# More idle bf16 products on TensorE, in groups behind steps of VectorE

### What does this kernel compute?

```python
x = x + deformable_conv(group_norm(x))        # depthwise 3x3, LayerNorm, gelu -> offsets, masks; 9 bilinear taps in 16 groups
x = linear_attention(x)                       # softplus(Q), softplus(K)
t = to_tokens(x)                              # 512 tokens x 128 channels
t = t + additive_attention(layer_norm(t))     # tanh(q_i + k_j + b), exp, weighted mean
t = t + product_key_experts(layer_norm(t))    # 8 heads, top 16 of 64 keys twice, top 16 of the sums, gelu
t = t + nonlocal_attention(layer_norm(t))     # batch-norm over all tokens, relu, theta/phi/g, softmax
t = t + mixture_of_experts(layer_norm(t))     # 16 experts, top 6, capacity; 2 shared
x = from_tokens(t)
```

### What does the change do?

More idle products, in eight places of TensorE's program. Some groups stand behind waits for a count of VectorE's steps: `conv_ready` (convolution), `winw_ready` (window weights), `ln_eps` (norm statistics), and in the peer stage, ahead of the last tile's transpose, `candq_ready`, `top2_ready` and `crec_ready`. Other engines' programs are the same.

```diff
             pe.wait_ge(s["idle_ready"], 1)
-
+            stay_busy(10, 7)
             pe.wait_ge(s["first_in"], 16)
             pe.wait_ge(s["gn_stats"], 1)
             mm(bank(0)[:, 0:2 * NB], wt("first", "gmat"), gst[:].rearrange("q a n -> q (a n)")).then_inc(s["gn_group"], 1)
 
+            stay_busy(8, 7)
             pe.wait_ge(s["gn_ready"], NB)
...
+            for k in range(8, K2 * NB, 2):
+                pe.wait_ge(s["conv_ready"], k)
+                stay_busy(3, 7)
             pe.wait_ge(s["conv_ready"], K2 * NB)
...
-            stay_busy(4, 7)
+            stay_busy(6, 7)
             transposed(0, (7, 7))
-            stay_busy(2, 6)
+            stay_busy(4, 6)
...
                 if b == 1:
+                    for k in range(2, K2 * len(DVE_SUMS), 2):
+                        pe.wait_ge(s["winw_ready"], k)
+                        stay_busy(2, 6)
                     pe.wait_ge(s["far_ready"], 1)
+                    stay_busy(2, 6)
...
-            stay_busy(12, 4)
+            stay_busy(11, 4)
+            pe.wait_ge(s["ln_eps"], NB + 1)
+            stay_busy(4, 4)
             transposed(1, (4, 3))
...
                 else:
+                    pe.wait_ge(s["candq_ready"], t)
+                    stay_busy(8, 4)
+                    pe.wait_ge(s["top2_ready"], t + 1)
+                    stay_busy(6, 4)
+                    pe.wait_ge(s["crec_ready"], t + 1)
+                    stay_busy(8, 4)
                     pe.wait_ge(s["pw_last"], 1)
                     last = nc.tensor.transpose(out, pw_sum[:], ident)
...
-            stay_busy(4, 4)
+            stay_busy(7, 4)
             transposed(3, (4, 3))
-            stay_busy(8, 0)
+            stay_busy(16, 0)
```

### What did one profiled run look like?

The page is one execution under the profiler, slowest core; times in us unless marked ns, Lnnn a source line. Parts: engine busy times, 40 slices in busy tenths (PEclk is TensorE's granted clock), DMA queues, the critical chain, the costliest instruction groups (busy, mean ns, idle before and its releaser), DMA issues.

```text
span 220.6 us, 2698 instructions
## 1 busy us (share of the span) xinstructions
PE 155.7 (71%) x773; PEld 94.0 (43%) x773; DVE 165.7 (75%) x780; ACT 65.0 (29%) x111; POOL 72.7 (33%) x115
## 2 busy tenths in 40 slices
PE   0489979918998986585750480502577999999994
PEld 0145665918996443123320220502463476533331
DVE  1695389996894465999699999999987467667352
ACT  0092483100000452979530084110200250532210
POOL 7202018947578202453105261634632002000000
PEclk9999995995999998579996597555557599999999
DMA  6910000000000000000000000000000000000001
GB/s 209 424 58 0 0 0 4 0 0 0 0 3 0 1 3 0 0 1 4 1 0 0 1 0 0 1 0 1 0 0 3 0 0 1 0 3 0 0 0 48
DMA packets 1281, 4.25 MB, mean 19 GB/s; under 512 B 113, under 2 KB 881, under 8 KB 1010
## 3 DMA queue, kind: packets, MB, share of 16 engines
q1 hardware_dynamic: 1120, 3.90, 4.5%
q10 hardware_dynamic: 146, 0.17, 0.3%
HBM read 3.81 MB, written 0.26 MB: 18 GB/s over the span
## 4 chain that ended last, share of the span: by engine, by line
DVE 55%; PE 32%; ACT 3%; issue 3%; POOL 3%; DMA 2%; POOLq 0%; DVEq 0%; ACTq 0%
PE ps L1110 29%; DVE simr L746 6%; DVE arena L721 6%; DVE wprod L647 5%; DVE conv_sb L752 4%; DVE conv_sb L743 4%; DVE candr L765 3%; DVE conv_sb L598 3%; DVE arena L302 3%; DVE ytaps L628 2%; DVE arena L777 2%; DVE win_w L314 2%; DVE arena L768 2%; DVE arena L762 2%; DMA x_sb<-x 2%
## 5 line engine op out<-in xcount | busy, mean ns | idle before, releaser
L1110 PE MATMUL ps<-w_first,arena 128*50 128x128 f32 x48 | 10.9, 422 | 21.6 <-POOL arena L433 21.6
L358 POOL TENSOR_TENSOR rstd<-veps,neg_half 128x2 f32<-128x2 f32 x10 | 7.1, 715 | 52.2 <-DVE veps L477 52.2
L1110 PE MATMUL ps<-arena,w_first 128*32 128x256 f32 (+1 forms) x164 | 16.8, 435 | 6.2 <-ACT arena L1024 6.2
L1110 PE MATMUL ps<-idle_work 128*128 128x512 bf16 (+1 forms) x61 | 19.5, 460 | 0.0
L1110 PEld LDWEIGHTS ps<-w_first,arena 128*50 128x50 f32 x48 | 9.5, 205 | 23.3 <-issue 13.5
L1110 PE MATMUL ps<-xlT,w_moe 128*128 128x512 f32 x36 | 18.7, 620 | 0.0
L647 DVE TENSOR_TENSOR wprod<-ps,win_w 128x640 f32<-128x640 f32 x20 | 15.6, 819 | 2.9 <-PE ps L1110 2.8
L721 DVE TENSOR_SCALAR arena<-qrep,kcol 128x256 f32<-128x256 f32 x49 | 15.3, 387 | 2.3 <-ACT kcol L1005 2.1
L368 POOL TENSOR_TENSOR wprod<-wprod 128x256 f32<-128x256 f32 x20 | 14.1, 726 | 8.9 <-DVE wprod L647 8.9
L1110 PE MATMUL ps<-w_first,wprod 128*128 128x128 f32 x100 | 15.2, 307 | 2.1 <-POOL wprod L368 2.1
L1110 PEld LDWEIGHTS ps<-arena,w_first 128*32 128x32 f32 (+1 forms) x164 | 10.0, 150 | 13.6 <-ACT arena L1024 10.4
(11 more groups left out here) (240 smaller groups left out, 341.1 us busy)
## 6 DMA issues: line engine op xcount, KB each, us to landing
w_moe<-pack_moe SPq DMA_DIRECT2D x1, 1728.0 KB, 10.4
w_peer<-pack_peer SPq DMA_DIRECT2D x1, 1057.5 KB, 6.7
w_conv<-pack_conv SPq DMA_DIRECT2D x1, 280.0 KB, 4.0
x_sb<-x SPq DMA_DIRECT2D x1, 256.0 KB, 3.6
out<-out_sb SPq DMA_DIRECT2D x1, 256.0 KB, 2.2
w_mid<-pack_mid SPq DMA_DIRECT2D x1, 232.0 KB, 4.1
w_first<-pack_first ACTq DMA_DIRECT2D x1, 167.0 KB, 3.5
rows<-row ACTq DMA_DIRECT2D x1, 2.8 KB
```

The source lines that it names most:

```text
L1110: return nc.tensor.matmul(out, lhsT, rhs, start=start, stop=stop)
```

### How fast was the old version?

| What | Value |
|---|---|
| Time, median of 3 | 220.12 us |
| Span of the profiled execution | 220.6 us |
| TensorE busy | 155.7 us (71%) |
| VectorE busy | 165.7 us (75%) |
| Chain that ended last | VectorE 55%, TensorE 32%, ScalarE 3%, GpSimd 3% |

### What was expected?

Chains of VectorE steps set the end; TensorE costs time only where VectorE waits, at a clock-dependent price. Terms -2.5 - 2.6 - 0.4 + 4.7 - 1.1 = -1.9 us gave 218.2 us, range 215.7 to 221.0.

### Faster or slower?

The edit cost 0.57% of the run time.

Over 20 runs of each kernel the changed one took 222.85 us and the one before 221.53 us: a ratio of 1.0057, 95% interval 1.0036 to 1.0079. The kernel is slower by a little over half a per cent. The kernel before scatters by itself, from 219.89 to 222.63 us in these runs.

A forecast was written before the change was run, and what follows sets the result against it.

The forecast's parts named there:

- block of idle products: Ahead of the last peer tile's transpose: 22 idle products run at once, about 5 us, making it some 4.7 us late.
- the start: First statistics to mask softmax maximum: a raised clock speeds transposes, biases, idle products and mask products, gaining 2.5 us.
- the window batches: Two images and two window sums at half rate hold VectorE up once; kept warm, they gain about 2.6 us.
- the queries: Queries behind the second layer norm: a gain of 0.4 us.
- strongest way to slower: Biases drop the clock, fifteen idle products delay first layer norm: start loses 2 us, 222.7 us; over 1% slower: 0.16.
- The tanh stage: From ScalarE's copy of the keys to the divisor ending the stage's first half: forecast difference 0.
- theta and phi: Products behind the last peer tile's idle products: the warm clock gives back about 1.1 us of their 2.41 us.

### Why was the prediction wrong?

Forecast was a gain of 1.9 us, to 218.2 us, within 215.7 to 221.0; measured were 222.85 us against 221.53, a loss of 1.3 us or 0.57%. The block of idle products that turns the change into a loss was named, with its mechanism, and priced nearly right: 4.7 us, or 3.6 us with the 1.1 us that the warm clock was to give back behind it. Added alone to the kernel before, the block cost 4.0 us. The step that failed is the gains set against it: 5.5 us for the start, the window batches and the queries, and the 1.1 us behind the block. With the block taken out the rest of the change gained 2.2 us (218.52 against 220.71 us), and 2.8 us with its waits kept (217.88), not 6.6.

- **The main cause of the loss: 22 idle products in front of the last peer tile's transpose.** They stand behind three waits on VectorE's steps, but in TensorE's order also behind the products of the tile before, and when TensorE comes to them all three waits are open: the last step ended at 158.70 us, TensorE came at 161.54 us. So the groups do not fill a gap, they stand on the chain. VectorE was idle for 5.43 us for the transpose. The change without them takes 218.52 us (ratio 0.9879), the kernel before with them alone 224.73 us (ratio 1.018), and with the waits kept and only the products taken out it takes 217.88 us (0.9885).
- **The block's size.** 22 products at 0.23 us less the 0.20 us wait of before is 4.9 us; the forecast has 4.7. In the profiled execution of the change the transpose came 5.2 us later behind pw_sum, the last sum on VectorE, than before: the block ran its first stretch, 161.8 to 164.0 us, at a mean granted clock of 0.76. With the clock at 1.00 all the way, in the kernel before with the block alone, it came 4.3 us later, and the 22 products took 4.75 us from their start to the transpose's, 0.216 us each. The Trainium skill, TensorE: Matmul & The Clock Gate, section "Wait — 56ns, not 53.3ns?", gives 215.7 ns from start to start for back-to-back products of 512 columns at the full clock and 426.7 ns at half; the trace agrees, with 0.216 us here and, in the change without the block, 0.42 us (seven products between 164.87 and 167.83 us) where the granted clock was 0.50.
- **The gains were read from one execution of a kernel that varies.** The front (from the first statistics of the group norm to the end of pw_sum) took 160.93 us in the profiled execution of before, and 159.04 us in that of the kernel with the block alone, which changes nothing in the front. The clock came up earlier there: the mask products took 1.26 instead of 2.14 us. So the change's front, 157.03 us, gains 3.9 us against the one execution and 2.0 us against the other; 5.5 were forecast. The forecast took half-rate durations of one execution for the kernel's own. Its starting time, 220.12 us from three runs, was low as well: the median of 20 is 221.53.
- **The start (to the maximum in the softmax of the masks), forecast at 2.5 us, gained 1.64 us** against the execution from which it was read and 0.77 us against the other, whose mask products were fast without the change. The ten and eight idle products did raise the clock: the input projection took 1.13 instead of 2.07 us. But behind the eight bias products, which have one contraction row, the granted clock fell to a mean of 0.66 (12.45 to 17.4 us), and the fifteen idle products took 5.10 us and held the transposes back by 0.92 us. The forecast named this as its strongest way to slower, with a loss of 2 us; it came in part. That this way was priced at 222.7 us, close to the measured 222.85, is luck: the start did not lose. Taking those fifteen products out is no better: the start then takes 20.72 instead of 19.65 us.
- **The window batches, forecast at 2.6 us, gained 2.68 us** against the same execution (18.56 to 15.88 us), as VectorE no longer stops for images and sums at half rate. Against the other, where this stretch took 17.78 us, they gained 1.90 us, so the close agreement is in part luck. The queries behind the second layer norm, forecast at 0.4 us, gained 0.22 us against the one and nothing against the other (21.44 us after, 21.43 there).
- **The tanh stage, forecast at nothing, lost 0.55 us** in the profiled execution. The clock is still full at its first buffer, whose products took 1.12 us (1.94 before), and it falls and comes back later in the stage: before, the products of the fifth buffer took 1.07 us; now they took 1.81 us (granted clock 0.56) and are on the chain, ahead of the values for the first half. It is not shown that the change causes this: two more kernels with the same program up to there, the change without the block and the change with only its waits, took 15.33 and 14.92 us for this stretch, against 15.53 us in the change and 14.98 us before.
- **The products theta and phi, forecast to give back 1.1 us, gave 0.46 us.** From their start to the scores' it took 2.33 us before and 1.87 us after, at a clock of 1.00. The forecast took nearly all of the 2.41 us of these products for half rate. But before, TensorE was busy through the whole stretch, 174.6 to 177.0 us, at a mean granted clock of 0.79, so that only its first part was; 2.33 us times 0.79 is 1.84 us, close to the 1.87.

### What carries over to other kernels?

A wait ahead of filler work makes the filler late enough, never early enough: whether it falls into a gap is set by when the engine comes to it in its own order. Compare the time at which the awaited steps end with the time at which the engine's previous work ends; if the wait is open by then, the filler products in front of a product that another engine waits for are paid (here 4.3 of the block's 4.75 us at the full clock). And before a gain from a warmer clock is entered in a sum, see in several executions of the old kernel how often that piece is cold.

### What did the runs show that was not expected?

- The clock of one and the same stretch differs from run to run. Behind pw_sum the mean granted clock was 0.50 from 161.3 to 164.8 us in the change without the 22 products and their waits, and 0.87 in the same stretch with the three waits kept, which were open when TensorE came. The tails, from the end of pw_sum to the last step, were 53.55 and 51.85 us: 1.7 us between two kernels with the same products. The Trainium skill, TensorE: Matmul & The Clock Gate, section "What's actually happening", says that the transition point varies with where the chip's free-running observation stands when the work arrives; the trace agrees in so far as equal work met the rise at different times.
- The records give a granted clock of 1.00 for the first 25 us of the kernel before, where products took the half-rate time: 1.11 us for four transposes from 16.46 us, 0.60 us for four at 75 us. Early in a span the durations, and not that column, tell the level.
- The eight bias products with one contraction row kept TensorE busy from 10.31 us on, and yet the granted clock behind them was 0.55 (12.45 to 14.5 us): a busy TensorE does not always keep its clock. Why it fell stays open: TensorE had also stood idle for 0.96 us just ahead of the input projection, and no run changed the biases.
